# Weights of an expert layer loaded in eight pieces beside a stream of row fetches, and ScalarE's Gelu of the fetched rows moved behind both gates

### What does this kernel compute?

```python
# _L2_cond_ref: per batch the two best of 8 experts, and a shared one
def _gemma_mlp(x, gate_w, up_w, down_w):      # 256 -> 1024 -> 256
    g = jnp.einsum('bsh,hi->bsi', x, gate_w)
    u = jnp.einsum('bsh,hi->bsi', x, up_w)
    return jnp.einsum('bsi,ih->bsh', jax.nn.gelu(g, approximate=True) * u, down_w)
...
out, _ = jax.lax.scan(step, jnp.zeros_like(x), (skill_gate, skill_up, skill_down, dense_w.T))
out = out + _gemma_mlp(x, shared_gate, shared_up, shared_down)

# _L0_ffn_ref: 8 heads x 8 picks = 64 rows a token, out of 4096
wd = expert_down[fi]
wu = expert_up[fi]
hidden = jax.nn.gelu(jnp.einsum('btd,bthkd->bthk', xn, wd), approximate=False)
hidden = hidden * jax.nn.relu(fs)
return jnp.einsum('bthk,bthkd->btd', hidden, wu)
```

### Which lines change?

Every load of a 3 MB weight set becomes eight loads of 384 KB. The pieces of set 1 for the first batch go out two a step from the start, those of the shared set one a step from step 4 on, and those of the second batch's two sets one a step, beginning two steps after the set's last use in the first batch. On ScalarE a chunk's `hidden_rows` stands behind the gate Gelus of both its steps instead of between them, and the copies of a block's finished accumulators (`keep`) stand ahead of `hidden_rows`. The amount of data and of arithmetic is the same.

```diff
+        PARTS = 8
...
-            def load_skill(b, s):
+            def load_skill(b, s, begun):
                 e = sp.value_load(g.pair_idx[0:1, b * 8 + s:b * 8 + s + 1], min_val=0, max_val=E8 - 1)
-                sp.dma_start(w[s][:], a["skills"][bass.ds(e, 1), :, :].rearrange("a p n -> p (a n)")).then_inc(wload[s], 16)
-
-            load_skill(0, 1)
-            sp.dma_start(w[2][:], a["skill_shared"]).then_inc(wload[2], 16)
+                for i, n in enumerate(begun):
+                    at = slice(i * nw // PARTS, (i + 1) * nw // PARTS)
+                    if n > 0:
+                        sp.wait_ge(g_ready, n)
+                    sp.dma_start(w[s][:, at], a["skills"][bass.ds(e, 1), :, at].rearrange("a p n -> p (a n)")).then_inc(wload[s], 16)
+
+            load_skill(0, 1, [i // 2 for i in range(PARTS)])
+            for i in range(PARTS):
+                at = slice(i * nw // PARTS, (i + 1) * nw // PARTS)
+                sp.wait_ge(g_ready, PARTS // 2 + i)
+                sp.dma_start(w[2][:, at], a["skill_shared"][:, at]).then_inc(wload[2], 16)
...
             for s in range(2):
-                sp.wait_ge(d_ready, n_q + (s + 1) * M2)
-                load_skill(1, s)
+                last = n_q + (s + 1) * M2
+                sp.wait_ge(d_ready, last)
+                load_skill(1, s, [last + 2 + i for i in range(PARTS)])
...
-                    pe.wait_ge(wload[s], 16 * (q // BPB + (s > 0)) if s < 2 else 16)
+                    pe.wait_ge(wload[s], 16 * PARTS * (q // BPB + (s > 0)) if s < 2 else 16 * PARTS)
...
             for j in range(len(plan)):
                 gelu(j)
-                if j % 2 == 0 and j // 2 < NCH:
-                    hidden_rows(j // 2)
+                ends = j > n_q and j % n_q == 1
+                if ends:
+                    keep(j // n_q - 1)
+                chunk = j // 2
+                if chunk < NCH and j % 2 == 1:
+                    hidden_rows(chunk)
...
-                if j > n_q and j % n_q == 1:
-                    keep(j // n_q - 1)
```

### What does the profiler show before the change?

How to read it: one execution, slowest core, us unless ns; L and a number is a source line. 1 busy time by engine, 2 the same in 40 slices (tenths; PEclk the granted TensorE clock), 3 DMA queues, 4 the chain that set the end, 5 groups by cost and what they waited for, 6 DMA issues and landing times. The chain is left out here.

```text
span 1636.3 us, 26823 instructions
## 1 busy us (share of the span) xinstructions
PE 1506.8 (92%) x10648; PEld 920.8 (56%) x10648; DVE 1072.3 (66%) x3225; ACT 448.8 (27%) x695; POOL 463.0 (28%) x392
## 2 busy tenths in 40 slices
PE   7998789999999999999987889889999999999882
PEld 3447668888888887444433334344444457543861
DVE  1639888696868745599885677634783398613735
ACT  2333111111111100232332233221112477612442
POOL 0001422323222512357665576500000000000363
PEclk9999899999999999999998999999999999999985
DMA  8910000000000013575656665520142027000235
GB/s 352 240 18 1 2 2 8 2 8 3 9 3 9 3 34 126 189 246 170 181 177 226 236 178 172 164 116 0 51 154 65 6 76 240 27 7 0 76 130 104
DMA packets 86992, 155.93 MB, mean 95 GB/s; under 512 B 42075, under 2 KB 56532, under 8 KB 84308
## 3 DMA queue, kind: packets, MB, share of 16 engines
q1 hardware_dynamic: 64852, 82.91, 15.4%
q0 software_dynamic: 22016, 71.32, 14.9%
HBM read 141.62 MB, written 16.78 MB: 97 GB/s over the span
## 5 line engine op out<-in xcount | busy, mean ns | idle before, releaser
L521 PE MATMUL peer_ps_h<-all_x,layer_down 128*128 128x256 f32 x768 | 180.8, 389 | 0.0
L659 POOL TENSOR_TENSOR peer_bm<-peer_bm,peer_slots 128x512 f32<-128x512 f32 x36 | 109.0, 3028 | 244.8 <-DVE peer_bm L755 244.8
L521 PEld LDWEIGHTS peer_ps_h<-all_x,layer_down 128*128 128x128 f32 x768 | 144.8, 193 | 22.0 <-issue 2.1
L560 PE MATMUL peer_ps_o<-peer_hg,layer_up 128*128 128x256 f32 x640 | 142.3, 380 | 1.1 <-DVE peer_hg L787 1.1
L1435 PE MATMUL skills_acc<-skills_hid,skills_w 128*128 128x512 f32 x256 | 123.9, 608 | 16.0 <-DVE skills_hid L1168 15.9
L560 PEld LDWEIGHTS peer_ps_o<-peer_hg,layer_up 128*128 128x128 f32 x640 | 120.5, 190 | 21.1 <-issue 3.3
L604 ACT ACTIVATE peer_hg<-peer_ps_h 128x512 f32<-128x512 f32 x96 | 57.3, 597 | 271.6 <-PE peer_ps_h L521 271.6
L1490 PE MATMUL skills_ps_g<-all_x,skills_w 128*128 128x512 f32 x256 | 123.4, 605 | 6.2 <-ACT skills_act_g L1506 6.2
L1490 PE MATMUL skills_ps_u<-all_x,skills_w 128*128 128x512 f32 x256 | 120.4, 592 | 0.0
L819 POOL DMA_INDIRECT layer_w<-expert_rows,all_route x88 | 88.1, 1001 | 57.6 <-issue 26.2
L819 POOL DMA_INDIRECT layer_qw<-expert_rows,all_route x88 | 88.1, 1001 | 53.5 <-issue 23.7
(11 more groups left out here) (457 smaller groups left out, 2617.3 us busy)
## 6 DMA issues: line engine op xcount, KB each, us to landing
four_ring<-in_l_w SPq DMA_DIRECT2D x8, 1024.0 KB, 4.8
quant_w<-in_l_w SPq DMA_DIRECT2D x32, 256.0 KB, 4.8
all_early<-in_l_w SPq DMA_DIRECT2D x26, 256.0 KB, 3.8
four_skill<-in_skills SPq DMA_DIRECT2D x2, 3072.0 KB, 10.9
skills_w<-in_skills SPq DMA_DIRECT2D x2, 3072.0 KB, 12.7
layer_down<-in_down SPq DMA_DIRECT2D x1, 4096.0 KB, 26.0
layer_up<-in_up SPq DMA_DIRECT2D x1, 4096.0 KB, 35.4
expert_rows<-in_up SPq DMA_DIRECT2D x1, 4096.0 KB, 41.0
```

Of the source, the lines that this page charges most:

```text
L521: mm = pe.matmul(ps_h[group % 2][:, r, :], down[:, c, j * P:(j + 1) * P], g.x[:, c, bass.ds(i * PB, PB)], start=(c == 0), stop=(c == C - 1))
L560: mm = pe.matmul(ps_o[:, c, :], up[:, j, c * P:(c + 1) * P], hg[half][:, j, :], start=(j == 0), stop=(j == NJ - 1))
L659: pool.tensor_tensor(bm[c % RING][:], bm[c % RING][:], slots[half][:, 2, c * PAIRS:(c + 1) * PAIRS].unsqueeze(2).to_broadcast([P, PAIRS, WJ]),
```

### How long did it take before?

| what | value |
|---|---|
| three timed runs | 1645.66, 1648.13, 1649.39 us |
| the profiled execution | 1638.1 us, span 1636.3 us |
| TensorE busy | 1506.8 us (92% of the span) |
| VectorE busy | 1072.3 us (66%) |
| ScalarE busy | 448.8 us (27%) |
| GpSimd busy | 463.0 us (28%) |
| HBM | 141.62 MB read, 16.78 MB written |
| first and last gate product of `skills` | 681.0 and 1238.3 us |
| TensorE busy from 880 to 920 us, granted clock | 33.57 of 40 us, 0.87 |
| DMA engines busy from 880 to 920 us | 60% |

### What happened to the run time?

New time over old: 0.9954, so close to no change.

| | before | after |
|---|---|---|
| median of five runs | 1645.66 us (1643.46 to 1649.39) | 1637.4 us (1636.18 to 1639.44) |
| ratio | | 0.9954, 95% interval 0.9941 to 0.9966 |
| the profiled execution | 1638.1 us, span 1636.3 | 1636.18 us, span 1634.5 |

The kernel became faster by 7.6 us by the ratio. The two profiled executions differ by 1.9 us only: that of before, at 1638.1 us, was quicker than each of its kernel's five timed runs. So the traces are compared stretch by stretch, and the runs decide what a part is worth.

The account below looks back on a forecast made before the run. It took GpSimd's fetches, 24.2 us a pair of chunks, to pace the stage. Stalls -8.5, new landing waits +3 and the Gelu -2.2 sum to -7.7 us, giving 1640.4 us, between 1634 and 1648.

Parts of the forecast that it names:

- GpSimd sets the pace; TensorE does not: Expert-layer stage, 680 to 1070 us: GpSimd's eight issues and landing wait set 24.2 us a pair of chunks, not TensorE.
- The two stalls of 10.92 and 8.11 us on VectorE: VectorE's waits for rows behind two whole 3 MB loads: 8.5 us to be had, not 19, from chunk 14 to 30.
- The 3 us: Cost put on 24 pieces of 384 KB, 1.4 us each, falling among the landings that GpSimd waits for.
- The sum has no gain from the first batch's pieces: The forecast's sum holds only -8.5, +3 and -2.2 us, with no term for the first batch's loads.
- The Gelu behind both gates is worth 2.2 us, once, at the last chunk: VectorE's second product loses its 2.19 us wait; only at the last chunk does this count, ending the last gather 2.2 us earlier.
- Sum -7.7 us: Whole kernel: -8.5 + 3 - 2.2 = -7.7 us, with TensorE's work behind the stage moving up whole.

### Why was the prediction right about the time, and where its sum was not?

**The main cause.** The stage is paced by GpSimd, which issues eight indirect fetches a chunk and waits for a landing ahead of every even chunk, 24 us a pair. Whatever holds those landings back moves the end. With one of eight fetches a chunk left out and all other engines doing the same work, the kernel fell from 1630.04 to 1596.68 us. While a whole 3 MB load ran, it took 81% of the DMA engines' time and the rows 10%, and fetches landed in 9.1 us instead of 3.6. Two such loads, those for the second batch, made GpSimd need 81.2 us (84.1 and 84.2 with the Gelu moved) from chunk 16 to chunk 22; with the pieces it needed 73.3 to 75.1. With the loads in pieces and ScalarE's order left as it was, the kernel became faster by 0.24 and 0.26% (ratios 0.9976 and 0.9974). What the whole change gained beyond that, 3 to 8 us, came only with the Gelu moved on top of the pieces, and is in part unexplained.

**Step by step.**

- *GpSimd sets the pace; TensorE does not.* Held, by the 33.4 us of the left-out fetch.
- *The two stalls of 10.92 and 8.11 us on VectorE are worth 8.5 us less about 3 us of new landing waits.* Held in kind and nearly in size: 6.6 us net between the two first traces against 5.5 forecast; three pairs took 74.6 us where three at 24.1 us are 72.3, so the pieces cost 2.3 us there. Alone the pieces measured 4.3 and 3.9 us by the ratios. The prediction counted 24 pieces; four loads are cut in eight, which makes 32. The 3 us were a guess that does not hang on the count.
- *The sum has no gain from the first batch's pieces.* Missed: GpSimd went from chunk 3 to chunk 4 in 13.7 us instead of 16.3 in the changed kernel, and in 14.5 and 14.1 with the pieces alone; with the first batch's 6 MB whole it took 15.9 to 16.6. The runs with only the second batch in pieces (0.9984, 0.9966 to 1.0002) are too wide to price it.
- *The Gelu behind both gates is worth 2.2 us, once, at the last chunk.* The chain there did get shorter, by 3 us, in every trace with the Gelu moved (30.8 to 31.1 us from chunk 30's fetches to step 65's transposes, the turn, against 33.6 to 34.0). But by itself the move, with that of the accumulators' copies in the same runs, bought nothing on one chip and 2.1 us on another: with whole loads the six chunks under them took 84.2 and 84.1 us instead of 81.2, which takes that gain away again, and the forecast had nothing there. Between the traces of before and after, TensorE's products behind the turn also gave 2.3 us back at a granted clock of 0.52 (8.9 us to the low-rank product instead of 6.6). Nothing ties that to the Gelu: the same stretch took 8.2 to 9.6 us in all three traces with pieces and the Gelu in its old place, and 8.9, 8.3 and 6.6 with the whole change.
- *Sum -7.7 us.* Measured -7.6 by the ratio on the first chip (0.9954), -11 and -12 on two others (0.9933 and 0.9925). The close match is partly luck: the gain of the first batch's pieces was left out, the part of the Gelu was paid only together with the pieces, and the clock took some of it back on that trace.

**The step that failed is that addition.** Moved alone, the Gelu measured 1.0005 and 0.9987; on one chip the pieces alone took 1639.84 us and both together 1631.4. Some 3 us of what both gained beyond their sum are seen in the traces: with the Gelu moved and the loads whole, GpSimd waited 11.75 and 11.14 us for the landing behind the first load, where the kernel before lost 7.71, so from chunk 16 to 22 the pieces remove some 10 us instead of 7. The cause that the traces suggest is the phase: the load went out as the odd chunk's fetches ended, and so fell into the wait for them. That is argued from three traces, not tried by shifting a load.

**What stays open.** The rest of that gain. Two stretches of the traces differ by several us between the pieces alone and the whole change. From chunk 12 to 16 GpSimd took 52.5 and 52.9 us in the two traces with the pieces alone, and in those of the whole change 53.0 on the first chip and 48.2 and 48.8 on the later ones, but 52.7 again with the whole change and TensorE kept busy. The longer ones hold gaps of VectorE, 0.5 to 1.2 us each, that wait for nothing the profile shows. Whether the Gelu's place makes them rarer or it was chance, so few traces can't tell. And from chunk 2 to 4 it took 32.2 and 31.7 us with the pieces alone, against 29.6 to 29.9 in all four traces with pieces and the Gelu moved. In the two slower ones TensorE began the stage at the lower clock (0.66 and 0.65 from 684 to 688 us, 1.00 in all others). The transposes at the head of the stage, ahead of the first moved Gelu, were slow already (up to 0.63 us where others took 0.38), so the Gelu's place is not what lowered it. Whether the timed runs had it too is not known.

### What carries over to other kernels?

Find the engine that would set the pace if all others were free, and test it by taking one unit of its work away: here one of eight fetches was worth 33 us, and a 2.19 us wait in 32 chunks on another engine almost nothing by itself. A large load beside a stream of small fetches costs what it adds to the landings that somebody waits for. Look at the shares of the DMA queues while the load runs, in windows no longer than it: here 81% to 10%, where a window twice as long shows 48% to 48%. The size of the packets and the phase of the load are the two things to try; neither was tried by itself here. Do not add the gains of two parts that meet in one queue; run each alone beside the whole on one chip.

### What did the runs show of the hardware that was not expected?

- VectorE ran instructions with nothing to wait for 0.5 to 1.2 us apart, with stalls of 2 to 5 us marked "remote" behind them, at the same few places in almost every trace, and nowhere in that of before. There the index search ahead of chunk 12's second product cost GpSimd about 3 us (27.4 us from chunk 12 to 14, against 24.7 before). What starves it was not found.
- The clock after the turn is not a matter of the idle time alone. After 2.87 us of idling the kernel with only the loads in pieces ran the transposes in 1.12 us; after 2.69 us the whole change on the same chip ran them in 0.66 us, at full clock, and so did the kernel before after 3.39 us.
- A 3 MB load from a hardware queue crowded out GpSimd's rows: 81.0% of the DMA engines' time against 9.8% from 872 to 880 us, at 118 packets of 24 KB against 94 of the rows' (3.4 KB on the mean). Behind it the rows had the engines to themselves. Beside pieces with packets of 3 KB the shares were 49.7% and 35.0%, at 207 packets against 174.
